# Warm-up matmuls in one block, statistics and a weight split moved between VectorE and GpSimd, in an eight-core attention and feed-forward kernel

## The diff under test

Four more warm-up matmuls run before x arrives (15 instead of 11), and the two behind the first transposes are gone. The low part of the first query weights is made by GpSimd instead of VectorE. On VectorE `x_split(1)` stands ahead of `x_norm(2)`, `x_norm(3)` between the two first query sums, `x_apply(3)` behind `q_norm(0, 0)`; GpSimd and ScalarE are reordered to match. In the feed forward the second rows' first statistics stand ahead of `hidden(1)`, the residual directly behind the centring, the second statistics ahead of `hidden(3)` and the norm ahead of `hidden(4)`.

```diff
--- before.py
+++ after.py
@@ -180,7 +180,7 @@
 
         CONSTS, F_DMAS, F_CASTS = 6, 6, 6
 
-        AT_START, AT_X = 11, (2, 0)
+        AT_START = 15
 
         def item_of(n):
             if n < LAST:
@@ -374,9 +374,10 @@
 
             for g in range(2):
                 x_rstds(g)
-            for g in range(2, NT // PT):
-                x_rstds(g)
+            wq_split(0)
+            x_rstds(2)
             q_rsqrt(0, 0)
+            x_rstds(3)
             q_rsqrt(0, 1)
             k_rsqrt(0)
             pool.wait_ge(q_normed, 2)
@@ -490,9 +491,9 @@
             wq_split(0)
             act.wait_ge(g_loaded, 16)
             x_evac(0)
+            x_evac(1)
             act.wait_ge(wkv_loaded, 16)
             act.activation(wkv[0][:, :, :], wkv_raw[:, :, :], ACT.Copy).then_inc(wkv_hi, 1)
-            x_evac(1)
             q_evac(0, ps_s[1])
             x_evac(2)
             kv_evac(0, ps_out)
@@ -721,19 +722,18 @@
                 x_norm(g)
             for g in range(2):
                 x_apply(g)
-            wq_split(0)
             dve.wait_ge(g_loaded, 16)
             x_split(0)
+            x_split(1)
             x_norm(2)
-            x_split(1)
-            x_norm(3)
             dve.wait_ge(wkv_hi, 1)
             nc.vector.tensor_tensor(wkv[1][:, :, :], wkv_raw[:, :, :], wkv[0][:, :, :], ALU.subtract).then_inc(wkv_lo, 1)
             x_apply(2)
             q_norm_sum(0, 0)
-            x_apply(3)
+            x_norm(3)
             q_norm_sum(0, 1)
             q_norm(0, 0)
+            x_apply(3)
             x_split(2)
             k_norm_sum(0)
             qt_split(0, 0, ps_s[0][:, 0:OWN])
@@ -938,22 +938,22 @@
             den_inverse(ITEMS - 1)
             hidden(0)
             y_add(ITEMS - 1)
+            dve.wait_ge(y_added, ITEMS)
+            rows_moments(1, rows_stats(1, 0))
             hidden(1)
             hidden_lo(0)
-            dve.wait_ge(y_added, ITEMS)
-            rows_moments(1, rows_stats(1, 0))
             centred = rows_centre(1)
+            summed = rows_residual(1, centred)
             hidden(2)
             hidden_lo(1)
-            summed = rows_residual(1, centred)
+            rows_moments(1, rows_stats(1, summed))
             hidden(3)
             hidden_lo(2)
-            rows_moments(1, rows_stats(1, summed))
+            rows_norm(1)
             hidden(4)
             hidden_lo(3)
             hidden(5)
             hidden_lo(4)
-            rows_norm(1)
             hidden(6)
             hidden_lo(5)
             hidden(7)
@@ -1122,7 +1122,6 @@
             pe.wait_ge(const_ready, CONSTS)
             for g in range(2):
                 x_transpose(g)
-                warm_up(AT_X[g], ps_out[:, 0:OWN], warm)
             q_project(0, ps_s[1])
             kv_project(0, ps_out, range(PT))
             x_transpose(2)
```

## The computation

```python
xn = layernorm(x, g_norm)                  # x: (4, 1024, 256) f32
q = l2norm(heads16(xn @ Wq) * 16) * 4      # 16 heads of 128
k, v = split(xn @ Wkv)                     # one k and one v for all heads
k = l2norm(k) * 4
out = softmax(q @ k.T) @ v                 # per head, 1024 keys
x2 = layernorm(x + layernorm(merge(out) @ Wout, g_out))
gate = silu((x2 @ w_gate) * s_gate)        # int8 weights, 256 -> 1024
up = (x2 @ w_up) * s_up
y = ((gate * up) @ w_down) * s_down        # 1024 -> 256
result = layernorm(x2 + y)
```

## The kernel as it stood

| what | value |
|---|---|
| time, median of 3 (range) | 289.62 us (289.53 to 289.68) |
| profiled execution | 289.81 us, span 288.0 us (core 3) |
| spans of cores 0 to 7 | 287.1, 286.6, 286.9, 288.0, 287.4, 286.7, 286.5, 287.2 us |
| mean granted TensorE clock, cores 0 to 7 | 0.998, 0.994, 0.998, 0.988, 0.994, 0.995, 0.996, 0.996 |
| busy share of the span, core 3 | PE 96%, DVE 93%, ACT 70%, POOL 12% |
| core 3, 0 to 31 us | PE waits of 2.3, 0.5, 0.4, 0.2 and 0.2 us |
| core 3, 254 to 288 us | one PE wait of 0.7 us |

### Its profile

One profiled execution on the slowest core, in us unless ns is written; L12 is line 12 of the kernel. 1 busy time (PEld: TensorE's weight loads), 2 busy tenths in 40 slices (PEclk: granted clock), 3 DMA queues, 4 the chain that ended last, 5 costly groups with the idle time before them and its releaser, 6 DMA issues.

```text
span 288.0 us, 4563 instructions; the slowest of 8 cores (286.5 to 288.0 us)
## 1 busy us (share of the span) xinstructions
PE 276.0 (96%) x1645; PEld 241.5 (84%) x1645; DVE 266.5 (93%) x432; ACT 203.0 (70%) x299; POOL 33.8 (12%) x59
## 2 busy tenths in 40 slices
PE   5899999999999999999999999999999999999891
PEld 4787888888888888888888888888889999899891
DVE  3898999989998999899989998999899999989794
ACT  2386998598889788978897859785758553515560
POOL 2373200020002000200020002000200000302022
PEclk9799999999999999999999999999999999999997
DMA  4870211021102110211021101110000000000011
GB/s 146 216 125 27 70 42 37 1 72 39 36 6 69 36 38 4 73 36 39 7 66 36 40 0 39 39 38 0 0 2 0 2 0 3 0 2 0 2 37 37
DMA packets 16935, 10.53 MB, mean 37 GB/s; under 512 B 4624, under 2 KB 16400, under 8 KB 16912
## 3 DMA queue, kind: packets, MB, share of 16 engines
q1 hardware_dynamic: 16640, 10.24, 14.0%
q10 hardware_dynamic: 272, 0.00, 0.1%
HBM read 6.56 MB, written 0.52 MB: 25 GB/s over the span
## 4 chain that ended last, share of the span: by engine, by line
PE 84%; DVE 9%; POOL 2%; DMA 1%; issue 1%; ACT 1%; POOLq 0%; DVEq 0%; ACTq 0%
PE ps_s L1067 29%; PE ps_out L1091 29%; PE ps_aux L1110 7%; PE ps_aux L1041 7%; PE ps_s L1184 3%; PE ps_aux L1099 2%; DMA x_own<-in_L_attn_x_dram 1%; PE ps_out L1087 1%; PE ps_s L1041 1%; PE ps_aux L1204 1%; DVE stats L812 1%; PE ps_out L1204 1%; POOL rstd L355 1%; DVE h L928 1%; POOL k_rnorms L355 1%
## 5 line engine op out<-in xcount | busy, mean ns | idle before, releaser
L480 ACT ACTIVATE p<-ps_s 128x1024 f32<-128x1024 f32 x60 | 61.7, 1029 | 32.8 <-PE ps_s L1067 32.1
L664 DVE TENSOR_TENSOR p_lo<-p,p_hi 128x1024 fp32r<-128x1024 f32 x60 | 72.8, 1215 | 5.0 <-ACT p_hi L481 4.9
L481 ACT ACTIVATE p_hi<-ps_s 128x1024 fp32r<-128x1024 f32 x60 | 61.6, 1026 | 0.0
L1067 PE MATMUL ps_s<-qT_lo,kT_hi 128*128 128x512 f32 (+1 forms) x152 | 54.8, 360 | 0.0
L1067 PE MATMUL ps_s<-qT_hi,kT_lo 128*128 128x512 f32 (+1 forms) x152 | 54.4, 358 | 0.0
L1067 PE MATMUL ps_s<-qT_hi,kT_hi 128*128 128x512 f32 (+1 forms) x152 | 54.4, 358 | 0.0
L1091 PE MATMUL ps_out<-p_hi,v_lo 128*128 128x512 f32 (+1 forms) x136 | 51.4, 378 | 0.0
L1091 PE MATMUL ps_out<-p_lo,v_hi 128*128 128x512 f32 (+1 forms) x136 | 50.1, 368 | 0.0
L1091 PE MATMUL ps_out<-p_hi,v_hi 128*128 128x512 f32 (+1 forms) x136 | 50.0, 367 | 0.0
L1067 PEld LDWEIGHTS ps_s<-qT_lo,kT_hi 128*128 128x128 f32 x152 | 28.7, 189 | 5.0 <-DVE qT_lo L658 0.3
L1067 PEld LDWEIGHTS ps_s<-qT_hi,kT_hi 128*128 128x128 f32 x152 | 28.6, 188 | 4.4
(11 more groups left out here) (170 smaller groups left out, 568.1 us busy)
## 6 DMA issues: line engine op xcount, KB each, us to landing
qT<-q_turns SPq DMA_DIRECT2D x48, 64.0 KB, 2.1
wq_raw<-in_L_attn_Wq_dram SPq DMA_DIRECT2D x8, 256.0 KB, 4.2
wo_raw<-in_L_attn_Wout_dram SPq DMA_DIRECT2D x8, 256.0 KB, 2.9
x_own<-in_L_attn_x_dram SPq DMA_DIRECT2D x2, 256.0 KB, 4.0
x_other<-in_L_attn_x_dram SPq DMA_DIRECT2D x2, 256.0 KB, 4.5
out_dram<-y SPq DMA_DIRECT2D x4, 128.0 KB, 1.8
wkv_raw<-in_L_attn_Wkv_dram SPq DMA_DIRECT2D x1, 256.0 KB, 5.2
wi_gate<-in_L_ffn_w_gate_dram SPq DMA_DIRECT2D x1, 256.0 KB, 6.3
```

Of the source, the lines that this page charges most:

```text
L480: act.activation(p32[n % NB][:, :], ps_s[n % 2][:, :], ACT.Exp, scale=SCALE)
L481: act.activation(p_hi[n % NB][:, :], ps_s[n % 2][:, :], ACT.Exp, scale=SCALE).then_inc(p_done, 1)
L664: nc.vector.tensor_tensor(p_lo[n % NB][:, :], p32[n % NB][:, :], p_hi[n % NB][:, :], ALU.subtract).then_inc(p_lo_done, 1)
L1067: ins = pe.matmul(ps_s[n % 2][:, j * (W // per):(j + 1) * (W // per)], kT[a][:, (j0 + j) * P:(j0 + j + 1) * P], qT[k % 2][w][:, hd, q], st ...
```

## On the chip

The kernel now needs 0.66% more time.

The changed kernel took 291.53 us (median; 291.40 to 291.81), the kernel before 289.65 us beside it: a ratio of 1.0066, 95% interval 1.0047 to 1.0086. It is slower, by 1.9 us. The profiled execution took 291.81 us, its span is 290.0 us.

A forecast was written before the change was run, and what follows sets the result against it. The prediction took the change to act in the front and between the feed forward's halves, with TensorE's long attention passing a shift on unchanged. Front +0.1 us on core 3, feed forward 0: 289.62 + 0.1 = 289.7 us, range 288.9 to 290.4.

The forecast's parts named there:

- Group 3's normalisation ahead of the split for the keys: VectorE in the front: x_apply(3), between query norm and x_split(2), makes x_split(2) about 0.65 us later, behind an earlier start.
- What the prediction said of the query norm: VectorE in the front: with x_norm(3) in x_apply(3)'s old slot, the norm starts about where it did after the first query sum.
- The weight split leaves VectorE where it waited anyway, and brings nothing: Front: moving the query weights' split off VectorE frees time where VectorE waited for ScalarE anyway; gain nothing.
- The feed forward's part, "0": Between the feed forward's halves: the second half starts within 0.1 us of where it did, counted as 0.
- The clock on the slowest core, 0.46 us off: Front, core 3: more warm-up shortens TensorE's idle stretch, the clock holds, 0.46 us off the way to the first query projection.
- the way in which the time was said to end slower: Query projection: without two matmuls between the transposes a core's clock falls, up to 2 us more; slower overall had chance 0.28.
- The second low part of x in time, 0.1 us: Front: having the second low part of x ready in time takes out another 0.1 us.
- Cores with a steady clock, 0.55 us later: Front, cores that held their clock: x_split(2) comes 0.55 us later; with spans of 287.1 to 287.4 us they reach core 3.

## Review

### Why the prediction was wrong

The forecast was 289.7 us, no change, with a range from 288.9 to 290.4 us; the kernel took 291.53 us. The main cause is VectorE's chain in the front, which lost time in two places, each at a hand-over with GpSimd: from the first query projection to the split of group 2, x_split(2), the median core took 8.63 us instead of 6.81 us. Groups are counted from 0, as in the code.

- **Group 3's normalisation ahead of the split for the keys: mis-sized, the largest miss.** The prediction said that x_apply(3) behind the query norm delays x_split(2), the head of the chain to the keys, by its own pitch of 0.65 us. It left out that the operand of x_apply(3) comes from GpSimd's root, which can't start before the statistics that the same change had moved back, and queues behind the query's root. VectorE stood idle 0.59 us for it. With this order alone put into the kernel before, x_split(2) came 1.21 us later after the first query projection (8.02 us against 6.81) and the kernel took 290.68 us beside 289.52 us; with it alone taken out of the changed kernel 1.22 us came back. What the prediction said of the query norm held: it starts 2.12 us behind the first query sum, 2.24 us before.
- **"The weight split leaves VectorE where it waited anyway, and brings nothing": the step that failed outright.** It was priced as VectorE time saved, not as GpSimd time spent beside VectorE. GpSimd's 1.26 us subtraction ran while VectorE normalised group 1, and that pair of instructions took 1.67 to 1.72 us instead of 0.73 us on six of eight cores; on five of them the second transposes waited 1.2 to 1.6 us for it (on the sixth, where the warm-up block held the first transposes up, 0.3 us). With the split back on VectorE the pair took 0.73 us on all eight cores and the kernel 290.68 us instead of 291.53 us.
- **The feed forward's part, "0": mis-sized by 0.3 us.** The prediction saw that the second rows would be ready about 1 us sooner, that the transposes' wait of 0.73 us would go and the low parts come later, and took VectorE's total work as the bound, by which the second half starts within 0.1 us of where it did. Its first matmul came 0.3 us later (18.88 us behind the first rows' transposes, 18.58 us before). The work is the same, the idle time isn't, and the same mistake was made as in the front: the work put between the second statistics and the norm shrank to one chunk, and GpSimd's root came out from behind it, 0.59 us of idle time against 0.33 us of another wait taken up. The stretch from the first transposes of x2 to the end grew from 37.17 to 37.49 us, and to 37.45 us with this part alone.
- **The clock on the slowest core, 0.46 us off: right in size for that core, with a reason that the rows leave open and no effect on the time that the runs resolve.** Core 3 kept its clock this time, its first four transposes took 0.63 us instead of 1.09 us, and its query projection came 2.73 us behind them instead of 3.17 us. With the warm-up block alone put into the kernel before, the time was 289.30 us beside 289.57 us, inside the noise. The prediction tied the slow transposes to the 2.25 us that TensorE sat idle before them. In the kernel before core 4 was as slow, 1.08 us and 3.17 us, after 0.67 us of idle time and with a granted clock that reads 1.00, and core 7 took 0.63 us after 1.50 us. So the length of the idle time alone doesn't decide it; what does isn't shown. Core 4's 287.4 us, which the prediction counted among the cores that held their clock, had the same loss in it. The row of core 4 before:

```profile
7.19 1.08 PE L1013 MATMUL ps_s<-ident,xhat 128*128 128x128 f32 x4 [0.67 <-DVE xhat L594]
```

  In the changed kernel core 3 was no longer the slowest. Two other cores fell later in the front. On core 4 ScalarE got the query weights only at 7.86 us and TensorE stood idle 2.1 us behind the transposes; the granted clock then read 0.62 from 12 to 16 us, and core 5 fell from 20 to 24 us. Both are the longest cores, at 290.0 us. The two rows, of core 4 and of core 5, give the stretch, its length, busy time of PE, PEld, DVE, ACT and POOL with counts, the granted clock, the DMA share and GB/s:

```profile
12.00:16.00 4.00, 4.00 (x25) 4.00 (x24) 1.79 (x4) 1.18 (x3) 1.25 (x2) 0.62 0.97 238
```

```profile
20.00:24.00 4.00, 4.00 (x23) 4.00 (x23) 3.18 (x7) 2.20 (x7) 2.91 (x5) 0.58 0.23 76
```

  This was the way in which the time was said to end slower, with up to 2 us. It happened on two cores and cost core 4 about 1.3 us (9.14 us to x_split(2) against 7.82 us), but the common loss isn't that: the next longest core, core 3, held its clock and took 289.7 us. Cores 2 and 6 held theirs too, and took 1.0 and 1.2 us more from their first transposes to the end; the rest of the 1.7 and 2.3 us by which their spans grew lies ahead of those transposes, for the most part because the longer warm-up block held them up by 0.6 and 1.05 us. That a fall comes of the two matmuls taken out isn't shown: in the kernel before 13 of 41 executions took more than 290.3 us, each with a longest core of 288.5 us or more at a mean granted clock of 0.982 to 0.993.
- **The second low part of x in time, 0.1 us:** right in direction. It was 0.20 us with group 3's order and the weight split both put back (6.61 us to x_split(2) against 6.81 us). In the changed kernel it didn't come on the five cores whose second transposes waited for the stretched normalisation: there the low part was late again.
- **Cores with a steady clock, 0.55 us later:** 1.0 us on the two where no stretched normalisation held the transposes up (7.82 us against 6.81), 1.8 us on the five where it did; one of these, core 5, lost its clock only after x_split(2).

The sum with measured terms: 1.2 us for the order, 0.85 us for the weight split on GpSimd, 0.3 us for the feed forward, less 0.2 us for the second low part, is 2.15 us; 1.9 us were measured. With the order and the weight split both put back and the rest of the change left in, the kernel took 289.64 us beside 289.52 us. On core 3, by the starts of its rows: 1.83 us more from the query projection to x_split(2) and 0.35 us more in the feed forward, less 0.44 us for the clock and less 0.05 us for an earlier start, is 1.7 us, by which its span grew.

### What to carry to other kernels

When an instruction is moved later, follow its result through the engine that it feeds and back: here each move of statistics left less of VectorE's work beside a root that takes GpSimd 1.2 to 1.3 us (add and power together), and exposed 0.59 us of it, in the front and in the feed forward alike. An engine with much idle time is not a free place for work: look at which instructions of the other engine it will run beside. And where every engine waits on the next in turn, price a move at the head of the longest chain (here the split for the keys), since the attention behind it passed the shift on whole: 223.9 us in both kernels.

### What the runs showed of the hardware

A subtraction of 128x512 float32 on GpSimd, with all operands in SBUF, stops VectorE's 128x256 float32 normalisation (SBUF to SBUF, scalars per row): of core 0's four normalisations of the own rows, median 0.405 us, one took 1.348 us, 0.94 us more, beside GpSimd's 1.26 us. The row is of the changed kernel (count, then shortest/median/longest ns, first and last start, form):

```profile
L595 DVE TENSOR_SCALAR xhat<-x_own,mv,rstd x4: 383/405/1348, 6.3 to 8.9; 128x256 f32<-128x256 f32 x4
```

The Trainium skill, page "SBUF — State Buffer", section "SBUF: two separate sides", says that VectorE and GpSimd share a pair of ports under an exclusive lock, which VectorE takes with an instruction in a two-port mode or with two inputs from SBUF: whichever engine starts first has the pair for the whole instruction, and the other fully blocks. The trace agrees in that GpSimd's split on core 0 started at 7.52 us and ended at 8.78 us, and that the first of VectorE's two instructions, started at 7.59 us, ended only 0.16 us behind it. No row shows in which mode VectorE's instruction ran.

The other way round GpSimd is held. Its add of 128x2 for the statistics of group 2 took 0.55 us on every core of the changed kernel, where the two before it on core 3 took 0.19 us: on core 3 it started at 13.12 us beside VectorE's subtraction for the key weights, both inputs in SBUF, from 12.96 to 13.62 us, and ended 0.05 us behind that. VectorE's work with an input in PSUM isn't held in these traces: on core 3 the second weight split on GpSimd (21.96 to 23.24 us) ran beside the key norm and the split of x, and they took their usual 0.69 and 0.87 us.
